# Two scan products added in TensorE's accumulation instead of on VectorE

### Which function is being tuned?

```python
W = _transform_matrix(v_raw_re, v_raw_im, log_sigma, dft_weight)
h = jnp.einsum('btd,de->bte', x.astype(jnp.complex64), W)
x_in = jnp.concatenate([h.real, h.imag], axis=-1) @ mix_w.T + mix_b
X = x_in[..., :D] + 1j * x_in[..., D:]
A = jnp.broadcast_to(decay.astype(jnp.complex64), h.shape)
_, states = lax.associative_scan(_scan_combine, (A, X), axis=1)
s_out = jnp.concatenate([states.real, states.imag], axis=-1) @ proj_w.T + proj_b
source = s_out[..., :D] + 1j * s_out[..., D:]
h_out = h * t_decay + source * forcing
x_out = jnp.einsum('btd,de->bte', h_out, jnp.linalg.inv(W)).real
...
h = h + x_out                      # residual, then layernorm and routing to the experts
```

### Which lines change?

`scan_out` drops its sum: the two products, each with a part for the real and one for the imaginary state, stay in memory, and `mixed` feeds all four of them to TensorE, which adds them in the bank. Five matmuls per chunk take the place of three. The products of a chunk take twice the room of its state, so they live in five places in turn; from the sixth chunk on `scan_out` waits for the matmuls of the chunk that had the place before. The waits of `split_act`, which overwrites these places with weights, are set to the chunks that use them.

```diff
-        state = region[:, 0:2, :].rearrange("p a n -> p (a n)").rearrange("p (c k n) -> p c k n", k=2, n=CW)
+        kept = region[:, 0:2, :].rearrange("p a n -> p (a n)").rearrange("p (q a n) -> p q a n", a=4, n=CW)
...
+        products = [kept[:, 0], kept[:, 1], kept[:, 2], kept[:, 3], turned, kept[:, 2], kept[:, 3], turned]
...
             def split_act(m):
 
-                after(act, s_ot, AHEAD * (m + 1))
+                after(act, s_ot, (2, NC - 1)[m])
...
             def scan_out(i):
                 after(dve, s_scan, i + 1)
-                dve.tensor_tensor(four(turned[:, 0:2, :]), seqs(U[:, 0:CW]), pair(tabP, 1), ALU.mult)
-                dve.tensor_tensor(four(turned[:, 2:4, :]), seqs(U[:, CW:2 * CW]), pair(tabP, 0),
-                                  ALU.mult).then_inc(s_prod, 1)
-                after(dve, s_prod, i + 1)
-                dve.tensor_tensor(state[:, i, :, :], turned[:, 0:2, :], turned[:, 2:4, :],
-                                  ALU.add).then_inc(s_state, 1)
+                if i > AHEAD:
+                    after(dve, s_ot, i - 2)
+                dve.tensor_tensor(four(products[i][:, 0:2, :]), seqs(U[:, 0:CW]), pair(tabP, 1), ALU.mult)
+                dve.tensor_tensor(four(products[i][:, 2:4, :]), seqs(U[:, CW:2 * CW]), pair(tabP, 0),
+                                  ALU.mult).then_inc(s_state, 1)
...
                 mm(bank[3][:, :], GH[:, 0, :], xT[:, w], True, False)
                 after(pe, s_state, i + 1)
-                mm(bank[3][:, :], GH[:, 1, :], state[:, i, 0, :], False, False)
-                mm(bank[3][:, :], GH[:, 2, :], state[:, i, 1, :], False, True).then_inc(s_ot, 1)
+                for q in range(2):
+                    for part_ in range(2):
+                        last = mm(bank[3][:, :], GH[:, 1 + q, :], products[i][:, 2 * part_ + q, :], False,
+                                  q == part_ == 1)
+                last.then_inc(s_ot, 1)
```

More of the change, by code:

```diff
@@ L233, in build @@
         s_small, s_small_sb = sem("s_small"), sem("s_small_sb")
-        s_mix, s_zr, s_prod, s_scan = (sem(n) for n in ("s_mix", "s_zr", "s_prod", "s_scan"))
+        s_mix, s_zr, s_scan = (sem(n) for n in ("s_mix", "s_zr", "s_scan"))
         s_pf, s_ot, s_ote, s_otT, s_h1 = (sem(n) for n in ("s_pf", "s_ot", "s_ote", "s_otT", "s_h1"))
@@ L288, in build @@
                      f_hl, f_y, f_ye, s_state, s_scan, s_zr, s_otT, s_xt, s_h, s_xev, s_ote, s_h1,
-                     s_emb, s_mv, s_sd, s_rs, s_st, s_xn, s_mix, s_prod, s_ot, s_zd, s_g)
+                     s_emb, s_mv, s_sd, s_rs, s_st, s_xn, s_mix, s_ot, s_zd, s_g)
         def after(eng, s, n):
```

### What does the profiler show before the change?

One profiled execution on the slowest core, in us unless ns is written; L12 is line 12 of the kernel. 1 busy time (PEld: TensorE's weight loads), 2 busy tenths in 40 slices (PEclk: granted clock), 3 DMA queues, 4 the chain that ended last, 5 costly groups with the idle time before them and its releaser, 6 DMA issues.

```text
span 890.9 us, 19965 instructions
## 1 busy us (share of the span) xinstructions
PE 654.0 (73%) x5716; PEld 484.2 (54%) x5717; DVE 591.4 (66%) x1612; ACT 391.8 (44%) x820; POOL 454.7 (51%) x678
## 2 busy tenths in 40 slices
PE   2989786767610999999994687887878862788880
PEld 2768553434310888888882344454545541677770
DVE  3378699787873566666663676778767643456668
ACT  1345434222440455555553355565665431344450
POOL 6788690074776933550003365575544345026775
PEclk9999998585655899999995587989798665899995
DMA  6599999850413212332101231222121001234445
GB/s 212 158 247 223 274 263 307 288 224 27 142 50 144 91 61 82 91 92 64 60 31 58 83 90 55 84 72 75 57 67 54 25 24 34 70 106 135 145 137 156
DMA packets 61692, 103.75 MB, mean 116 GB/s; under 512 B 10048, under 2 KB 43072, under 8 KB 60864
## 3 DMA queue, kind: packets, MB, share of 16 engines
q1 hardware_dynamic: 50208, 76.14, 28.4%
q0 software_dynamic: 10672, 26.23, 9.8%
q10 hardware_dynamic: 752, 0.66, 0.2%
HBM read 78.09 MB, written 60.29 MB: 155 GB/s over the span
## 4 chain that ended last, share of the span: by engine, by line
PE 51%; DVE 17%; issue 11%; POOL 9%; DMA 4%; ACT 4%; SPq 2%; ACTq 0%; POOLq 0%; DVEq 0%
PE PS L1515 38%; PE PS L1750 7%; POOL region L454 3%; DMA early<-xbuf 3%; PE PS L1555 3%; POOL xbuf L602 3%; PE PS L1719 2%; DVE early L1423 2%; DVE work L1149 2%; DVE work L1139 1%; DVE work L1142 1%; DVE work L1146 1%; ACT xn L824 1%; POOL region L637 1%; DVE h L1332 1%
## 5 line engine op out<-in xcount | busy, mean ns | idle before, releaser
L602 POOL DMA_INDIRECT xbuf<-xrow,pos x128 | 135.9, 1062 | 135.5 <-DVE pos L1211 99.0
L1515 PE MATMUL PS<-work,region 128*128 128x256 bf16 (+1 forms) x1448 | 160.8, 345 | 0.0
L858 ACT ACTIVATE work<-PS 128x512 f32<-128x512 f32 x117 | 69.8, 597 | 166.6 <-PE PS L1515 162.5
L1305 DVE TENSOR_TENSOR work<-work,PS 128x512 f32<-128x512 f32 x117 | 80.4, 687 | 84.0 <-PE PS L1515 74.2
L637 POOL DMA_INDIRECT region<-ybuf,pos x96 | 94.8, 988 | 72.7 <-DMA ybuf<-work 43.2
L1515 PEld LDWEIGHTS PS<-work,region 128*128 (+1 forms) x1448 | 106.0, 109 | 30.4 <-issue 12.3
L1423 DVE TENSOR_REDUCE early<-PS 128x2 f32<-128x512 f32 x128 | 83.4, 685 | 47.5 <-PE PS L1515 43.8
L1750 PE MATMUL PS<-region,work 128*128 x1404 | 97.5, 219 | 2.3 <-DVE work L1310 1.7
L1750 PEld LDWEIGHTS PS<-region,work 128*128 128x128 bf16 x1404 | 87.6, 98 | 6.0 <-issue 3.3
L1515 PE MATMUL PS<-early 128*128 128x256 f32 x280 | 77.0, 410 | 6.7 <-DVE early L1060 3.4
L905 ACT ACTIVATE work<-PS 128x512 f32<-128x512 f32 x128 | 69.3, 593 | 28.0 <-PE PS L1515 27.8
(11 more groups left out here) (329 smaller groups left out, 1276.5 us busy)
## 6 DMA issues: line engine op xcount, KB each, us to landing
xbuf<-blank SPq DMA_DIRECT2D x1, 17280.0 KB, 85.2
ybuf<-blank SPq DMA_DIRECT2D x1, 17280.0 KB, 149.8
early<-xbuf SPq DMA_DIRECT2D x78, 128.0 KB
ybuf<-work SPq DMA_DIRECT2D x78, 128.0 KB
region<-stack_dram SPq DMA_DIRECT2D x90, 64.0 KB
region<-w SPq DMA_DIRECT2D x2, 2048.0 KB
stack_dram<-HL SPq DMA_DIRECT2D x15, 256.0 KB, 2.2
region<-w POOLq DMA_DIRECT2D x3, 1024.0 KB, 5.4
```

The costliest lines, as they stand in the source:

```text
L602: pool.indirect_dma_start(xbuf, bass.IndirectOffsetOnAxis(ap=pos[:, t, k:k + 1], axis=0), xrb[:, t, :], None).then_inc(s_scat, 16)
L858: act.activation(sg[:, j % 2, :], bank[2 * (j % 2)], ACT.Silu).then_inc(f_sg, 1)
L1305: dve.tensor_tensor(h32[:, j % 2, :], sg[:, j % 2, :], bank[2 * (j % 2) + 1], ALU.mult).then_inc(f_hm, 1)
L1515: return pe.matmul(o, lhsT, rhs, start=first, stop=last)
```

### What were the times without the change?

| | |
|---|---|
| time, median of 3 | 891.8 us (887.01 to 894.34) |
| the profiled execution | 892.71 us, span 890.9 us |
| busy: TensorE, VectorE, ScalarE, GpSimd | 654.0, 591.4, 391.8, 454.7 us |
| chain that ended last, by engine | PE 51%, DVE 17%, issue 11%, POOL 9% |
| scans of the first four chunks | from 102 to 148 us of the span |
| steps m = 0 to 8 (mixed, norm, routing) | from 146 to 268 us |
| first mixture of experts begins | at 289 us |
| mean granted TensorE clock, 146 to 188 and 188 to 256 us | 0.73 and 0.63 of full speed |

### What happened to the run time?

The edit hardly moved the run time (-0.31%).

The changed kernel takes 890.17 us (median; 884.9 to 893.53) beside 892.32 us for the kernel before in the same rounds: ratio 0.9969, 95% interval 0.9957 to 0.9980, that is 2.8 us less (1.8 to 3.8); here and below, microseconds against the kernel before are worked out from the ratio, not from the two medians. The profiled execution took 889.89 us, its span 888.1 us.

A forecast was written before the change was run, and what follows sets the result against it. Two nearly level paths, VectorE's and TensorE's `mixed`, were taken to bound 146 to 256 us, then the scatters' last positions. -1.9 - 2.4 + 3.8 is -0.5, the clock another -1 or so: 890.5 us, range 884.5 to 897.

The forecast's parts named there:

- a cost in step 0: In step 0 TensorE had been idle 3.67 us, and the added matmuls would fill that gap; no cost was counted.
- the cost in step 6: In step 6, where VectorE's and TensorE's paths are level, two added matmuls cost 1.9 us if the clock has risen.
- the worth of the clock: Over the kernel, a busier TensorE falls to the lower clock a little less often: another -1 us or so.
- The first four sums: VectorE ready for its weight split at 143.7 instead of 148.56 us; ScalarE's copy ends at 146.65, so about 1.9 us gained.
- Two of the last four sums: The sums at 158.07 and 211.29 us stand on the chain, worth 2.4 us; the other two lie beside TensorE's work.
- The matmuls cost 1.9 us in step 2: In step 2 TensorE itself is the chain, so two added matmuls cost 1.9 us if the clock has risen.
- everything shift with the last positions: After 256 us, everything was to shift with the last positions that the scatters wait for; no size given.
- The slack of steps 3, 4 and 5: In steps 3, 4 and 5 slack of 2 to 4 us takes in the two added matmuls per chunk.
- The strongest way to the other side: Clock stays low; pairs cost 3.5 us or more in steps 1, 2, 4, 5, 6: 902 us; slower by over 1%: 0.10.

### Why was the prediction right?

The prediction was 890.5 us, no change that matters, and the time is 890.17 us, 0.31% less than before. **The main cause: VectorE's sums stood on the path that sets the end, and TensorE takes about half of that gain back.** With the sums gone and nothing put in their place the kernel takes 5.2 us less than before (ratio 0.9942, 0.9921 to 0.9962); with the two added matmuls per chunk and the sums kept it takes 1.2 us more, within its interval of no change (1.0013, 0.9994 to 1.0032); with both, 2.8 us less. So the matmuls cost some 2.4 us once the sums are gone (5.2 less 2.8). That this is more than the 1.2 us beside the sums lies within the intervals; what speaks for it is the trace of step 0, below.

That the number fits to 0.3 us is partly luck. The prediction had 1.3 us less than the 891.8 us then known; measured were 2.8 us (1.8 to 3.8) less than 892.32. Its terms were off in both directions: a cost in step 0 was put at nothing, the cost in step 6 and the worth of the clock were put too high, and a gain from the clock of the matrix inversion was not foreseen.

In what follows, step m is the time from the scaling of one chunk's norm by ScalarE to that of the next and ends with that of chunk m; step 0 begins with VectorE's weight split, its first work after the first five scans, and in step m TensorE does the matmuls of chunk m+1. Traces were taken of the kernels before and after and of four others: the matmuls added with the sums kept, the sums left out with nothing added, and the change in the first or the last four chunks alone.

- **The first four sums, 4.9 us of work: "1.9 us remain", since VectorE's weight split must wait for ScalarE's copy.** Right. Removing the sums alone brought the split 1.9 us nearer to the start of the scans (46.77 us instead of 48.66). In the changed kernel's profile it is 3.2 us: the matrix inversion ahead of the copy ran at a mean granted clock of 1.00 between 100 and 146 us, 0.96 before. This wait now moves with the inversion. As long as VectorE set the split it came at 48.65 us, in three traces within 0.02, one of them with the inversion at 1.00. So some 1.3 us of the profiled gain come from the clock in that one execution, and only a kernel without these sums can use them; how many of the other executions had it is not known.
- **Two of the last four sums, 1.2 us each.** Right. Step 4 is 1.28 us shorter in all three kernels without that sum (13.43 instead of 14.71), with the added matmuls and without. Step 1 is 1.6 us shorter in the two traces where VectorE alone was relieved there. The sum measured 1.23 us in the row; where it stood on the path, the path moved by that much in step 4 and by 0.4 us more in step 1, where a pause of VectorE of some 0.3 us went with it. The Trainium skill, "VectorE: DVE Perf Modes", section on the TRN2 errata, gives (N + 151) / 0.96 ns for an f32 addition of two tensors, by estimate 1224 ns at N = 1024; the trace agrees, with 1226 ns as the median of the eight sums before.
- **The matmuls cost 1.9 us in step 2, where TensorE is the chain.** Right in kind, a little high: step 2 grew by 1.5 us with the matmuls alone and by 1.6 with the whole change.
- **In step 0 the added matmuls fill a gap of 3.67 us in TensorE's work and cost nothing.** Wrong for the changed kernel. The gap is there only as long as VectorE is late: before, TensorE's transposes of chunk 1 waited for ScalarE, and ScalarE for VectorE's statistics of chunk 0. With the sums kept, step 0 is 7.36 us with three matmuls per chunk and with five. With the sums gone and three matmuls it is 7.39, and 1.90 us of the gap are left. With both it is 9.09, and 0.78 are left: VectorE arrives earlier, finds TensorE not done, and 1.7 us of the gain are given back. The prediction read the slack from the trace before and did not take from it what the change itself uses up.
- **1.9 us in step 6, where both paths are level.** Too large. The step grew by 0.8 to 1.3 us, but the time from the first scatter of chunk 4 to the last of all by only 0.3 to 0.7, for a third engine sets the end there. GpSimd's timeline has eight scatters for each chunk, most of them 1.27 us apart. Already in the kernel before, GpSimd waited for the positions of chunk 4 and then had no idle time over 0.31 us up to the last scatter at 280.08 us; the positions of chunk 5 were just in time:

```profile
232.51 0.97 POOL L602 DMA_INDIRECT xbuf<-xrow,pos  x1 [0.30 <-issue]
234.36 1.04 POOL L602 DMA_INDIRECT xbuf<-xrow,pos  x1 [0.88 <-DVE pos L1211]
...
244.98 0.97 POOL L602 DMA_INDIRECT xbuf<-xrow,pos  x1 [0.30 <-DVE pos L1211]
```

  The changed kernel goes from chunk 3 into chunk 4 with hardly a wait, and the longer step 6 shows as 0.45 us of extra waiting for the positions of chunk 5:

```profile
230.84 0.97 POOL L603 DMA_INDIRECT xbuf<-xrow,pos  x1 [0.31 <-issue]
232.21 1.04 POOL L603 DMA_INDIRECT xbuf<-xrow,pos  x1 [0.40 <-issue]
...
244.34 0.97 POOL L603 DMA_INDIRECT xbuf<-xrow,pos  x1 [0.75 <-DVE pos L1211]
```

  From the first scatter of chunk 4 to the last of chunk 7 all six kernels took 45.3 to 46.4 us, however long step 6 was (11.15 to 12.77 us). So most of what steps 6 and 7 gain or lose does not reach the end. The prediction let everything shift with the last positions; it was mainly those of chunk 4.
- **The slack of steps 3, 4 and 5 takes the matmuls in.** Right for steps 4 and 5: step 4 is 13.43 us with five matmuls and with three, and step 5 lasted 13.71 to 13.76 us in all six traces. Step 3 was 0.3 us shorter with the matmuls alone and 0.4 to 0.5 us longer in three traces, one of which (the change in the first four chunks) adds no matmuls there; what lengthened it is open.
- **A busier TensorE sits less often at the lower clock, worth 1 us.** The clock rose in the steps, the time did not follow. With the matmuls alone the mean granted clock went from 0.73 to 0.84 and from 0.63 to 0.72, and the kernel was not measurably faster or slower. (The 1.3 us at the split, above, come from the clock in another stretch.) Most of the rise belongs to the added work (with the sums left out and nothing added the means were 0.76 and 0.66): in step 4 the three matmuls of the kernel before ran at a granted clock of 0.50, the lower level, to their end; of the five in the changed kernel the first two did, and the other three ran at 0.99. The Trainium skill, "TensorE: Matmul & The Clock Gate", Part 1, says that the clock is held down by default and that activity releases it; the traces agree, with the mean of 0.73 before and 0.84 with nothing but the added matmuls.
- **The strongest way to the other side, 902 us with each pair at 3.5 us or more.** It did not come: where the clock began low, in steps 4 to 6, the pair lengthened the run of matmuls by 0.9 to 1.7 us in the changed kernel and by up to 2.4 us with the change in the last four chunks alone, as the clock rose on the way.

Open: how the 2.8 us divide between the two halves. The change in the first four chunks alone took 0.9977 of the time before (0.9960 to 0.9994), in the last four alone 0.9974 (0.9954 to 0.9995). The trace of the first shows the 1.9 us at the split taken back in steps 0 and 2, and so no gain; but that execution was the longest of its twelve, and where the others gained is not known. Ten of the other eleven had a higher mean granted clock over the whole execution (0.848 to 0.855 beside 0.846), which would fit a split that follows the inversion, but no trace of them shows it.

### What carries over to other kernels?

Slack read from the trace before is slack against the path that the change shortens: take the gain from it first, then ask whether the added work still fits. Work moved from one engine to another that is nearly level with it is worth the difference at each step, not the time removed (here 9.8 us off VectorE became 5.2 us on the path and 2.8 us in the end). And look one queue further: here GpSimd's scatters of the last four chunks took 45.3 to 46.4 us in every kernel, so a step after their start was worth little to the end.

### What was not expected of the hardware?

A pair of f32 matmuls of 512 columns had no fixed price where the granted clock began at its lower level. At the upper level it cost 1.72 us. In step 4, in which the run of matmuls began low, it cost 0.9 us: the run from its start to its evacuation grew from 5.50 to 6.41 us (203.82 to 209.32 and 203.45 to 209.86 us of the two spans).

```profile
205.66 3.62 PE L1515 MATMUL PS<-region,GH 128*128 128x512 f32 x4
```

```profile
205.30 4.52 PE L1515 MATMUL PS<-region,GH 128*128 128x512 f32 x8
```

The granted clock was 0.50 from 203.82 to 209.28 us before, and 0.50 from 203.45 to 207.10 and then 0.99 after. Up to that rise TensorE had done the same matmuls in both kernels, so the length of the run is not what brought it; no run shows what did. With the change in the last four chunks alone the same pair cost 2.4 us in steps 5 and 6.
